# Second cross-attention: GpSimd waits for the landing of every four gathers of expert rows

## The chip, the cores and the metric

One core of a Trainium2 chip runs the whole program as one launch. The metric is the device time of one execution in microseconds (us), the median of three runs. One further execution was taken with the hardware profiler; all rows below come from that one, and times in it count from its first instruction.

## The reference, cut to what matters

Four residual steps on 2,048 tokens of 256 numbers (4 batches of 512): a sliding-window cross-attention, a mixture of 32 experts (8 per token, plus a shared one), a second cross-attention in another form, and a mixture of 8 experts (2 per token, plus shared ones).

```python
x = x + tanh(g_xattn[0]) * window_attention(layernorm(x), ctx, ctx)
x = x + tanh(g_ffn[0])   * moe_32_experts_top8(layernorm(x), ...)
x = x + tanh(g_xattn[1]) * similarity_attention(layernorm(x), ctx, ...)
x = x + tanh(g_ffn[1])   * moe_8_experts_top2(layernorm(x), ...)
```

The change touches the end of the second step. There each token's result is the sum of its eight experts' outputs, each times its weight: `out = sum_k w[t, k] * expert_output[t, k]`. The third step needs the finished `x` of a batch, since it begins with that batch's layer norm.

## The kernel before, in words

Tokens lie on partitions in 16 tiles of 128 (`TILES`), four to a batch (`TPB`). The step with 32 experts runs 80 pairs of blocks; each pair's output rows are stored by SyncE's queue to the HBM tensor `y_rows0` (L1246), sorted by expert. To bring the rows back into token order, GpSimd (POOL) issues indirect DMAs: for each tile eight gathers (`TOP0`), one for each of a token's experts, of 128 rows of 256 numbers, 128 KB each. This is `gathers(t)` in `pool_a1` (L2080 to L2086), and its gather is the instruction of L2084. The tile goes into one of three buffers (`yg0[:, t % CG]`, CG = 3), and each buffer has its own semaphore, `r1_yg[t % CG]`, which a gather raises by 16 when it has landed. From the fourth tile on, `gathers(t)` first waits until VectorE (DVE) has summed tile t - 3 (`r1["ca"]`, L2082), since the two share a buffer.

DVE sums a tile in `combine(t)` (L1965 to L1972): it waits for all eight gathers of the tile, then runs eight multiply-adds into `x`. Before that, GpSimd's first gather waits until all the stores of the 80 pairs have landed (L2089).

GpSimd has one more duty in this stage: `ln_rsqrt` (L729 to L734), the inverse root of the layer norm's variance, two short instructions (L732, L734). For the second cross-attention (n = 2) the one of batch b is written behind `gathers(4b + 4)` in GpSimd's program (L2090 to L2097), so batch b's layer norm waits until the gathers of the next batch's first tile have been issued. `ln_rsqrt(2, 3)` comes after the last gather. The ones with n = 3, for the norm of the step after, stand behind `gathers(9)` and `gathers(13)` and at the end.

DVE's order is written out by hand (L2043 to L2077): it sums tiles 0 to 3, then for each batch takes the norm's statistics (`ln_stats`, L722 and L726), waits for GpSimd's root, normalises (L739), and so on through the attention of the batch, with the sums of the next batch's four tiles spread among them: the first after `maximum_negated`, the next two after `features(b, 1)` and the first residual, the last at the batch's end. TensorE, ScalarE and DVE pass the batch on in one chain: transposes (L1816), scores (L1827), softmax, probabilities transposed (L1839), attended context (L1875), output (L1893), residual (L2039). The next batch's transposes wait for its layer norm.

SyncE's queue, once the last store is issued, starts four loads of 1.5 MB each, the weights of the last step (`load_routed1`, L1690, tile `wres`). The context for batches 2 and 3 is loaded during the attention of batches 0 and 1 (L1795, L1798).

Of the kernel before, what the change touches and what calls it, by code (L numbers as in the profile page):

```python
# [8 lines left out]
TILES = TOKENS // P  # L9
# [16 lines left out]
E0, TOP0, GROUPS0, TOPG0 = 32, 8, 8, 4  # L26
# [4 lines left out]
BLOCKS1 = TILES * TOP1 + E1 - 1  # L31
BLOCKS0 = TILES * TOP0 + E0
PAIRS0 = BLOCKS0 // 2
XG0, XG, YS, CG = 4, 4, 3, 3

ALU = mybir.AluOpType
# [23 lines left out]
def gated_xattn_moe_kernel(nc, x_in, kt_in, v_in, ctx_in, ctxt_in, consts_in, gates_in, rw0_in, w0_in,  # L60
                           wsim_in, w1row_in, bsim_in, wqv_in, bqv_in, rw1_in, rbias1_in, w1_in, out):
    ctx = ExitStack()
    with ctx:
# [3 lines left out]
        def sem(name):  # L67
            return ctx.enter_context(nc.semaphore(name))
# [272 lines left out]
        r1_yg = [sem(f"r1_y_gathered{i}_") for i in range(CG)]  # L341
# [387 lines left out]
        def ln_rsqrt(pool, n, b):  # L729
            ts = slice(TPB * b, TPB * b + TPB)  # L730
            pool.wait_ge(s_ln[n], 2 * b + 2)
            nc.gpsimd.tensor_scalar(varp[:, ts], meanvar[:, ts, 1], EPS, None, ALU.add).then_inc(s_lnp[n], 1)  # L732
            pool.wait_ge(s_lnp[n], 2 * b + 1)
            nc.gpsimd.tensor_tensor(rstd[:, ts], varp[:, ts], minus_half[:, :], ALU.pow).then_inc(s_lnp[n], 1)  # L734
# [58 lines left out]
        def moe0_tensor(pe):  # L793
# [76 lines left out]
            def rows_transposed(i):  # L870
                pe.wait_ge(r1_xg[i % XG0], 32 * (i // XG0 + 1))
                if i >= 2:
                    pe.wait_ge(r1["xt"], i - 1)
                for s in range(2):
                    for c in range(CH):
                        mm = pe.transpose(bank[i % 2][:, (2 * s + c) * P:(2 * s + c + 1) * P],  # L876
                                          xg0[:, i % XG0, s, c * P:(c + 1) * P], ident)
                mm.then_inc(r1["tr"], 1)
# [13 lines left out]
            def hidden_transposed(i):  # L892
                pe.wait_ge(r1["h"], i + 1)
                if i >= 2:
                    pe.wait_ge(r1["hs"], i - 1)
                elif i == 0:
                    pe.wait_ge(m.hh, 2 * BATCH)
                for s in range(2):
                    mm = pe.transpose(bank[4 + i % 2][:, s * P:(s + 1) * P], rhid0[:, i % 2, s, :], ident)
                mm.then_inc(r1["ht"], 1)  # L900

            def down(i, es):
                pe.wait_ge(r1["hs"], i + 1)
                if i >= 2:
                    pe.wait_ge(r1["ys"], i - 1)
                for s in range(2):
                    w = wres0[:, bass.ds(es[s] + SH0, 1), 2 * CH * FF:WCOLS].rearrange("p e d -> p (e d)")
                    mm = pe.matmul(bank[6 + i % 2][:, s * DIM:(s + 1) * DIM], rhidt0[:, i % 2, s, :], w,  # L908
                                   start=True, stop=True, skip_group_check=True)
                mm.then_inc(r1["y"], 1)  # L910
# [26 lines left out]
            was = None  # L937
            for i in range(PAIRS0):
                if 2 * i in (8, 16):
# [3 lines left out]
                if i:  # L943
                    hidden_transposed(i - 1)
                if i + 1 < PAIRS0:
                    rows_transposed(i + 1)
# [3 lines left out]
                was = es  # L950
            hidden_transposed(PAIRS0 - 1)
            down(PAIRS0 - 1, was)

        def moe0_scalar(act):
# [24 lines left out]
            def rows_by_token(t):  # L979
                act.wait_ge(r1["rh"], t + 1)  # L980
                if t >= 2:
                    act.wait_ge(r1["ids"], t - 1)
                nc.scalar.activation(rowt[:, t % 2], rowhot0[:, t % 2], ACT.Copy, scale=token[:, t:t + 1]).then_inc(r1["rt"], 1)
# [8 lines left out]
            def hidden_copy(i):  # L992
                act.wait_ge(r1["ht"], i + 1)
                if i >= 2:
                    act.wait_ge(r1["y"], i - 1)
                nc.scalar.activation(rhidt0[:, i % 2], bank[4 + i % 2][:, 0:2 * P].rearrange("p (s f) -> p s f", s=2),  # L996
                                     ACT.Copy).then_inc(r1["hs"], 1)

            def y_copy(i):
                act.wait_ge(r1["y"], i + 1)  # L1000
                if i >= YS:
                    act.wait_ge(r1_yst[i % YS], 16 * (i // YS))
                nc.scalar.activation(yb0[:, i % YS], bank[6 + i % 2][:, :].rearrange("p (s d) -> p s d", s=2),  # L1003
                                     ACT.Copy).then_inc(r1["ys"], 1)
# [15 lines left out]
            for t in range(TILES):  # L1020
                rows_by_token(t)
            for i in range(PAIRS0):
                if i:
                    hidden_copy(i - 1)
                routed_silu(i)
                if i:
                    y_copy(i - 1)
            hidden_copy(PAIRS0 - 1)
            y_copy(PAIRS0 - 1)
# [1049 lines left out]
        def pool_a1(pool):  # L2079
            def gathers(t):  # L2080
                if t >= CG:
                    pool.wait_ge(r1["ca"], t - CG + 1)  # L2082
                for k in range(TOP0):
                    nc.gpsimd.indirect_dma_start(  # L2084
                        out=yg0[:, t % CG, k, :], out_offset=None, in_=y_rows0,
                        in_offset=bass.IndirectOffsetOnAxis(ap=slot0[:, t, k:k + 1], axis=0)).then_inc(r1_yg[t % CG], 16)  # L2086

            for i in range(YS):
                pool.wait_ge(r1_yst[i], 16 * len(range(i, PAIRS0, YS)))  # L2089
            for t in range(TILES):  # L2090
                gathers(t)
                if t >= TPB and t % TPB == 0:
                    ln_rsqrt(pool, 2, t // TPB - 1)
                if t >= TPB and t % TPB == 1 and t // TPB >= 2:
                    ln_rsqrt(pool, 3, t // TPB - 2)
            ln_rsqrt(pool, 2, 3)
            ln_rsqrt(pool, 3, 2)  # L2097
# [80 lines left out]
        @block.gpsimd  # L2178
        def _(pool):
            attention_pool(pool)  # L2180
            moe0_pool(pool)
            pool_a1(pool)
            moe1_pool(pool)
# [57 lines left out]
```

## Time and profile before

| what | value |
|---|---|
| median of 3 runs | 1183.54 us (1180.12 to 1191.77) |
| the profiled execution's own time | 1194.44 us |
| its span, first to last instruction | 1192.7 us |
| busy in the span: TensorE / VectorE / ScalarE / GpSimd | 75% / 53% / 38% / 46% |
| granted TensorE clock, mean over the span | 0.879 of full speed |

Time outside the span is 1.7 us. The profiled execution was 10.9 us longer than the median of the others, so a duration read in the profile is set against 1194.44 us, and what is worked out from it is then put on the median. The rows name lines of the kernel file (L2084 is line 2084), engines, and tiles as output<-inputs; issuing a DMA counts as an instruction of its engine, its landing is told apart.

### The profile page before, as it was taken

The numbers are of one execution on the slowest core, as the hardware profiler recorded it, in microseconds if no ns is written. First come the engines' busy times: TensorE is split into PE (matmuls) and PEld (weight loads), VectorE is DVE, ScalarE is ACT, GpSimd is POOL, SyncE is SP. The second block draws the span as 40 slices with busy tenths as digits, with TensorE's granted clock in tenths as the row PEclk, the third lists the DMA queues.
The fourth block names the chain that finished last, engine by engine and source line by source line (L and its number), as shares of the span: only waits on it lengthen the run. The fifth ranks groups of instructions, "written<-read, shape, count | busy, mean of one in ns | idle before, by whom it ended". The sixth has DMA issues, their size and how long they took to land.

```text
span 1192.7 us, 18373 instructions
## 1 busy us (share of the span) xinstructions
PE 896.4 (75%) x5494; PEld 707.0 (59%) x5494; DVE 634.6 (53%) x1542; ACT 449.1 (38%) x940; POOL 548.1 (46%) x621
## 2 busy tenths in 40 slices
PE   3468888849769999999895038586678995999910
PEld 2457777747557777777674016263546784788810
DVE  6679999974844443333221335565634479333322
ACT  4569889943533333333232021303032431122200
POOL 7256656551345555555352775666201232323245
PEclk9789999976879999999998558787888999899965
DMA  8830000019125455555766633232103000232234
GB/s 247 209 85 2 0 0 0 1 53 385 72 71 151 147 147 145 150 146 146 234 121 187 226 97 115 86 104 71 36 1 97 27 1 5 75 89 89 74 96 131
DMA packets 65642, 122.88 MB, mean 103 GB/s; under 512 B 10176, under 2 KB 41408, under 8 KB 65440
## 3 DMA queue, kind: packets, MB, share of 16 engines
q1 hardware_dynamic: 48336, 74.84, 19.5%
q0 software_dynamic: 17232, 47.08, 15.1%
q8 instruction: 43, 0.70, 0.3%
q14 instruction: 31, 0.25, 0.1%
HBM read 80.59 MB, written 32.37 MB: 95 GB/s over the span
## 4 chain that ended last, share of the span: by engine, by line
PE 51%; DVE 22%; issue 7%; POOL 6%; ACT 5%; DMA 5%; SPq 2%; DVEq 0%; POOLq 0%; ACTq 0%
PE bank L887 13%; PE bank L1372 6%; PE bank L1893 4%; DVE ptl L611 4%; POOL yg L2084 3%; PE bank L1827 3%; PE bank L876 3%; PE bank L1393 3%; DVE rhid L1151 3%; DVE nmax L603 3%; PE bank L1875 3%; ACT rsil L990 2%; PE bank L1310 2%; PE bank L421 2%; DMA yg<-y_rows,slot 2%
## 5 line engine op out<-in xcount | busy, mean ns | idle before, releaser
L1223 POOL DMA_INDIRECT xg<-xn_rows,rowid x160 | 151.4, 946 | 156.6 <-PE bank L876 107.7
L887 PE MATMUL bank<-wres,xgt 128*128 x640 | 175.0, 397 | 8.8 <-DVE rhid L1151 2.3
L2084 POOL DMA_INDIRECT yg<-y_rows,slot x128 | 125.2, 978 | 74.2 <-issue 36.6
L887 PEld LDWEIGHTS bank<-wres,xgt 128*128 128x128 f32 x640 | 111.0, 193 | 48.6 <-issue 39.8
L1144 DVE COPY xgt<-bank 128x512 f32<-128x512 f32 x80 | 55.3, 691 | 147.1 <-PE bank L876 114.4
L539 ACT ACTIVATE prob<-bank,nmax 128x256 f32<-128x256 f32 x256 | 111.5, 510 | 8.1 <-DVE nmax L603 8.1
L421 PE MATMUL bank<-consts,prob 128*128 128x128 f32 x512 | 82.2, 284 | 36.9 <-DVE ptl L611 34.6
L603 DVE TENSOR_REDUCE nmax<-bank 128x2 f32<-128x512 f32 x128 | 87.6, 685 | 16.1 <-PE bank L408 15.5
L529 ACT ACTIVATE pth<-bank 128x512 f16<-128x512 f32 x128 | 80.1, 626 | 31.1 <-PE bank L421 30.8
L611 DVE TENSOR_TENSOR ptl<-bank,pth 128x512 f16<-128x512 f32 x128 | 87.1, 680 | 0.9 <-ACT pth L529 0.8
L908 PE MATMUL bank<-wres,rhidt 128*128 x320 | 83.3, 383 | 5.6 <-ACT rhidt L996 5.6
L421 PEld LDWEIGHTS bank<-consts,prob 128*128 128x128 f32 x512 | 56.6, 144 | 51.9 <-ACT prob L539 26.0
L1372 PE MATMUL bank<-wres,xgt 128*128 x312 | 84.0, 394 | 1.2 <-DVE xgt L1591 1.2
L1970 DVE SCALAR_TENSOR_TENSOR x<-yg,w,x 128x256 f32<-128x256 f32 x128 | 62.3, 486 | 39.5 <-DMA yg<-y_rows,slot 35.5
L655 POOL TENSOR_TENSOR qm<-qst,consts 128x512 fp32r<-128x512 f32 x64 | 68.3, 1097 | 21.7 <-ACT qst L471 21.7
L408 PE MATMUL bank<-kst,qm 128*128 (+1 forms) x256 | 77.4, 385 | 0.0
L1816 PE MATMUL bank<-consts,xn 128*128 128x128 f32 x32 | 7.8, 427 | 86.5 <-DVE xn L739 86.5
L1674 POOL DMA_INDIRECT xg<-xn_rows,rowid x39 | 37.0, 949 | 77.2 <-PE bank L1362 73.8
L908 PEld LDWEIGHTS bank<-wres,rhidt 128*128 128x128 f32 x320 | 61.2, 192 | 14.5 <-issue 6.3
L1003 ACT ACTIVATE yb<-bank 128x512 f32<-128x512 f32 x80 | 47.8, 597 | 47.4 <-PE bank L908 40.2
L405 PE MATMUL bank<-band,identb 128*128 (+1 forms) x128 | 50.9, 398 | 18.0 <-ACT prob L539 8.9
L990 ACT ACTIVATE rsil<-bank 128x256 f32<-128x256 f32 x80 | 30.7, 383 | 85.0 <-PE bank L887 85.0
(263 smaller groups left out, 1957.5 us busy)
## 6 DMA issues: line engine op xcount, KB each, us to landing
y_rows<-yb SPq DMA_DIRECT2D x80, 256.0 KB, 2.8
kst<-khl SPq DMA_DIRECT2D x32, 224.0 KB, 5.7
wres<-in_w SPq DMA_DIRECT2D x2, 3072.0 KB, 17.4
wres<-in_w SPq DMA_DIRECT2D x1, 6144.0 KB, 34.7
wres<-in_w SPq DMA_DIRECT2D x4, 1536.0 KB, 14.6
y_rows<-yb SPq DMA_DIRECT2D x39, 128.0 KB, 2.1
xn_rows<-xn SPq DMA_DIRECT2D x8, 512.0 KB, 4.9
xg<-xn_rows,rowid POOLq DMA_INDIRECT x199, 3.0
```

Source lines behind the costliest of these rows:

```text
L408: mm = pe.matmul(sp[:, hh * WIN:(hh + 1) * WIN], qm[:, par, hh, k, :], ks, start=False, stop=True, skip_group_check=True)
L421: mm = pe.transpose(bank[2 + (k + 1) % 2][:, hh * WIN + kb * P:hh * WIN + kb * P + P], prob[:, (k + 1) % 4, hh, kb * P:(kb + 1) * P], ident)
L529: nc.scalar.activation(pth[:, (k + 1) % 4], bank[2 + (k + 1) % 2][:, :].rearrange("p (a b) -> p a b", a=2), ACT.Copy).then_inc(s_pth, 1)
L539: e = nc.scalar.activation(prob[:, k % 4, hh, :], s_bank(k, par)[:, hh * WIN:(hh + 1) * WIN], ACT.Exp, bias=nmax[:, k % 4, hh:hh + 1])
L603: nc.vector.tensor_reduce(nmax[:, k % 4, :], s_bank(k, par)[:, :].rearrange("p (a b) -> p a b", a=2), AX_X, ALU.max, negate=True).then_inc ...
L611: nc.vector.tensor_tensor(ptl[:, k % 4], bank[2 + k % 2][:, :].rearrange("p (a b) -> p a b", a=2), pth[:, k % 4], ALU.subtract).then_inc(s ...
L655: nc.gpsimd.tensor_tensor(qm[:, par, hh, pairs], f32(qst[:, pairs, :]), m, ALU.mult).then_inc(s_qm, 1)
L887: mm = pe.matmul(bank[2 + i % 2][:, s * DIM:(s + 1) * DIM], xgt0[:, i % 2, s, c, :], w[:, c], start=(c == 0), stop=(c == CH - 1), skip_gro ...
L908: mm = pe.matmul(bank[6 + i % 2][:, s * DIM:(s + 1) * DIM], rhidt0[:, i % 2, s, :], w, start=True, stop=True, skip_group_check=True)
L1223: nc.gpsimd.indirect_dma_start(out=xg0[:, i % XG0, s, :], out_offset=None, in_=xn_rows0, in_offset=bass.IndirectOffsetOnAxis(ap=rowid0[:, ...
L1372: mm = pe.matmul(bank[2 + j % 2][:, u * DIM:(u + 1) * DIM], xgt[:, j % 2, c, :], w[:, c], start=(c == 0), stop=(c == CH - 1))
L2084: nc.gpsimd.indirect_dma_start(out=yg0[:, t % CG, k, :], out_offset=None, in_=y_rows0, in_offset=bass.IndirectOffsetOnAxis(ap=slot0[:, t, ...
```

## The change

After the fourth and after the eighth gather of each tile, GpSimd waits until all gathers of that buffer so far have landed, before it goes on. The last tile's eighth gather has no wait behind it, so there are 31 waits. Nothing else is changed.

```diff
@@ -31,6 +31,7 @@
 BLOCKS1 = TILES * TOP1 + E1 - 1
 BLOCKS0 = TILES * TOP0 + E0
 PAIRS0 = BLOCKS0 // 2
+REST = 4
 XG0, XG, YS, CG = 4, 4, 3, 3
@@ -2084,6 +2085,8 @@
                     nc.gpsimd.indirect_dma_start(
                         out=yg0[:, t % CG, k, :], out_offset=None, in_=y_rows0,
                         in_offset=bass.IndirectOffsetOnAxis(ap=slot0[:, t, k:k + 1], axis=0)).then_inc(r1_yg[t % CG], 16)
+                    if k % REST == REST - 1 and (t, k) != (TILES - 1, TOP0 - 1):
+                        pool.wait_ge(r1_yg[t % CG], 16 * (TOP0 * (t // CG) + k + 1))
```

## Rows read from the trace of the kernel before

**Rows 1.** The page: the chain that ended last, by line, share of the span.

```profile
PE bank L887 13%; PE bank L1372 6%; PE bank L1893 4%; DVE ptl L611 4%; POOL yg L2084 3%; PE bank L1827 3%; PE bank L876 3%; PE bank L1393 3%; DVE rhid L1151 3%; DVE nmax L603 3%; PE bank L1875 3%; ACT rsil L990 2%; PE bank L1310 2%; PE bank L421 2%; DMA yg<-y_rows,slot 2%
```

**Rows 2.** The chain in order of time, stage's entry: start us, us, what.

```profile
644.89 2.30 DMA y_rows<-yb
647.21 0.70 issue
...
697.27 0.94 POOL yg L2084
698.60 1.06 POOL rstd L734
```

**Rows 3.** Timeline of POOL: start us, us, engine line op [idle before <-releaser].

```profile
647.91 0.94 POOL L2084 DMA_INDIRECT yg<-y_rows,slot  x1 [22.92 <-DMA y_rows<-yb]
649.16 0.94 POOL L2084 DMA_INDIRECT yg<-y_rows,slot  x1 [0.30 <-issue]
...
724.95 0.94 POOL L2084 DMA_INDIRECT yg<-y_rows,slot  x1 [4.94 <-DVE x L1970]
...
738.15 0.94 POOL L2084 DMA_INDIRECT yg<-y_rows,slot  x1 [2.91 <-DVE x L1970]
...
747.03 0.95 POOL L2084 DMA_INDIRECT yg<-y_rows,slot  x1 [0.30 <-issue]
754.75 0.23 POOL L732 TENSOR_SCALAR varp<-meanvar 128x4 f32<-128x4 f32 x1 [6.78 <-DVE meanvar L726]
755.07 1.05 POOL L734 TENSOR_TENSOR rstd<-varp,minus_half 128x4 f32<-128x4 f32 x1
...
779.41 0.94 POOL L2084 DMA_INDIRECT yg<-y_rows,slot  x1 [1.35 <-DVE x L1970]
...
793.76 0.95 POOL L2084 DMA_INDIRECT yg<-y_rows,slot  x1 [4.14 <-DVE x L1970]
...
802.64 0.95 POOL L2084 DMA_INDIRECT yg<-y_rows,slot  x1 [0.30 <-issue]
809.13 0.23 POOL L732 TENSOR_SCALAR varp<-meanvar 128x4 f32<-128x4 f32 x1 [5.55 <-DVE meanvar L726]
```

**Rows 4.** Timeline of DVE: statistics of a batch (L726), sums of a tile (L1970).

```profile
695.64 0.38 DVE L726 BATCH_NORM_AGGREGATE meanvar<-stats 128x2 f32<-128x6 f32 x4
...
748.68 4.12 DVE L1970 SCALAR_TENSOR_TENSOR x<-yg,w,x 128x256 f32<-128x256 f32 x8
754.28 0.38 DVE L726 BATCH_NORM_AGGREGATE meanvar<-stats 128x2 f32<-128x6 f32 x4
...
803.07 4.12 DVE L1970 SCALAR_TENSOR_TENSOR x<-yg,w,x 128x256 f32<-128x256 f32 x8
808.66 0.38 DVE L726 BATCH_NORM_AGGREGATE meanvar<-stats 128x2 f32<-128x6 f32 x4
```

**Rows 5.** L2084, issue to landing: 640 to 668, 668 to 700, 700 to 760 us.

```profile
DMA to landing us min/median/max: 3.3/5.7/6.3
...
DMA to landing us min/median/max: 2.7/2.8/3.1
...
DMA to landing us min/median/max: 2.7/2.8/4.1
```

**Rows 6.** DMA issues by line (KB each, median us to landing): the weight loads.

```profile
wres<-in_w SPq DMA_DIRECT2D x4, 1536.0 KB, 14.6
```

**Rows 7.** Windows: us, busy PE, PEld, DVE, ACT, POOL, PEclk, DMA share, GB/s.

```profile
647.00:667.00 20.00, 0.00 (x0) 0.00 (x0) 3.90 (x8) 0.00 (x0) 14.52 (x16) 0.50 1.01 378
667.00:715.00 48.00, 11.60 (x24) 5.37 (x24) 19.17 (x49) 7.00 (x13) 37.03 (x39) 0.55 0.38 112
...
698.20:753.00 54.80, 40.73 (x133) 26.24 (x133) 27.13 (x68) 13.29 (x25) 32.79 (x35) 0.78 0.34 99
753.00:808.00 55.00, 38.71 (x133) 24.59 (x133) 32.28 (x90) 11.89 (x24) 34.24 (x36) 0.81 0.32 96
...
862.00:912.00 50.00, 40.81 (x151) 26.95 (x152) 17.41 (x56) 14.19 (x29) 2.54 (x4) 0.81 0.00 0
```

## The prediction, made before the changed kernel was run

> **What bounds the kernel now.** I read the page's chain first, then the chain in order of time around the gathers, then the timelines of GpSimd (POOL) and VectorE (DVE) side by side, then the landing times of the gathers, and last the windows.
>
> The chain names the gather of L2084 on POOL with 3% of the span, some 36 us [rows 1]. In order of time one sees where: the last store lands at 647.2, and from 647.91 to 698.2 the chain is POOL alone, gather after gather, up to the root of the first batch's layer norm at 698.60 [rows 2]. These are 40 gathers, tiles 0 to 4, each starting 1.25 us after the one before: 0.94 of issuing and 0.30 between [rows 3]. DVE had the first batch's statistics ready at 696.02 (695.64 + 0.38) [rows 4], so POOL came 2.2 us after it: this entry is bound by POOL's issuing, not by the data, whose landing overlaps the next issues.
>
> From the root of batch 0 on, the chain goes through TensorE, ScalarE and DVE, one batch every 53 to 55 us, and POOL is beside it. There it waits: 4.94 and 2.91 us for DVE to free a buffer, and 6.78 us for the statistics of batch 1; in the next batch 1.35, 4.14 and 5.55 [rows 3]. So POOL has slack at each batch's end, but of one size that can be counted.
>
> **What the change adds.** No instruction is moved or removed and no transfer changes; 31 waits are added on POOL. Behind each of them stands the next gather of POOL's queue, and behind the waits that follow gathers 4, 8, 9, 12 and 13 the root of a layer norm, for which DVE waits, and behind DVE the whole attention of that batch.
>
> *One wait.* Without it the next gather starts 1.25 us after the fourth gather's start. With it, it starts when the fourth gather has landed, plus the restart. Landing takes 2.8 us from the start of the issue where nothing else moves, and 5.7 in the first 20 us [rows 5]. There the DMA engines are full (share 1.01, 378 GB/s from 647 to 667, then 0.38) [rows 7], because the four weight loads, 14.6 us each in the median, run beside the gathers [rows 6]. The restart of POOL after a gather's own landing is not in the trace. The low bound is the 0.30 us between two gathers with no wait [rows 3], the high one the 0.70 from the last store's landing to the first gather, where three waits stand in a row [rows 2]; a gain is excluded, since the smallest landing of all, 2.7, is already over the 1.25 that the next start is away. I take 0.4, near the low end, since one wait stands here and not three. So a wait costs 2.8 + 0.4 - 1.25 = 1.95 us, or 5.7 + 0.4 - 1.25 = 4.85 beside the weight loads. A wait with the root behind it costs 2.2: the root would start about 1.0 after the fourth gather's start, and now starts 3.2 after it.
>
> *The entry.* The first group starts at 647.91, its fourth gather at 651.7, and it lands at 657.4; the second runs from 657.8 and lands at 667.2, just where the loads end. So two waits at 4.85, seven at 1.95 and the tenth, in front of the root, at 2.2: 9.7 + 13.65 + 2.2 = 25.6 us. Nothing covers it. DVE's statistics move by the seven waits ahead of tile 3's last landing, 9.7 + 5 x 1.95 = 19.5, to 715.5, and POOL comes to the root's main instruction at 698.60 + 25.6 = 724.2, now some 8 us after DVE. The root is late by 25.6.
>
> *Batch 0 to batch 1.* Counted from the end of the root (699.66) [rows 2], POOL has issued tile 8's last gather at 747.98, 48.3 us later, and 4.64 + 2.61 = 7.25 of that is waiting for DVE beyond the usual 0.30 [rows 3]. Its own work is 41.1. The eight waits add 7 x 1.95 + 2.2 = 15.9, and 0.5 for the landings beside the context loads (up to 4.1 us) [rows 5]: 57.4. The waits for DVE are gone then: POOL would come to them 8.3 and 12.2 us later than it did without those pauses, which were 4.6 and 7.25 in sum. The statistics of batch 1 are ready 55.0 after the root (754.28 + 0.38) [rows 4], and the root followed 0.1 later. So POOL is 2.3 us late: its slack of 6.8 is used up.
>
> *Batch 1 to batch 2.* From 756.12 to 803.59 are 47.5, less 1.05 + 3.84 of waiting: 42.6 of its own, with the extra root behind tile 9 [rows 3]. Eight waits, two with a root behind them: 6 x 1.95 + 2 x 2.2 + 0.5 = 16.6. Sum 59.2, against statistics at 52.9 (809.04) [rows 4] and a root at 53.0: 6.2 late. POOL has become the bound of this batch. The sums on DVE do not: tile 11 would be landed some 44.8 after the root and is summed at 46.95 (803.07), tile 7 at 43.0 and 49.0 (748.68) [rows 4].
>
> *Batch 2 to batch 3 and after.* The last tiles are 13 to 15, the last gather has no wait behind it, and the root of batch 3 has no fifth tile ahead of it; POOL idles before it. Nothing is late. What follows, the last step, moves as a whole; the weights that it needs are loaded 250 us ahead.
>
> Sum: 25.6 + 2.3 + 6.2 = 34.1 us. By the ends of the restart (26 waits count, 10 + 8 + 8): 31.5 at 0.30, 41.9 at 0.70. Against the profiled execution's own time that is 1194.4 + 34.1 = 1228.5; it was 10.9 over the median of the plain runs, so on the median 1183.5 + 34.1 = 1217.6 us.
>
> **A rule weighed.** The row for a gather's landing is 2.8 us alone, 5.7 beside the weight loads [rows 5]. The Trainium skill ("DMA: Bandwidth & Descriptors", Anatomy of one DMA) gives about 2.0 us fixed plus bytes over 436 GB/s, here an estimate of 2.3 us for 128 KB, whatever runs beside it. By it a wait would cost 1.45 and the whole change some 16 us. The trace does not agree: its smallest landing is 2.7. The same page (Latency and other measured facts) has the fixed part grow with the load on HBM, and in that direction the 5.7 agrees with it.
>
> **The rivals.**
> - *Only the entry is paid, 25.6 us, 1209 us.* The later waits would have to fit into POOL's slack, which needs some 1.3 us a wait in batch 1 (10.4 over 8). For it: POOL idles at every batch's end now [rows 3]. Against: 2.7 as the smallest landing gives 1.75 even with the shortest restart.
> - *Landings get shorter, some 16 us, 1200 us.* With at most four gathers in flight, landing could fall to the 2.3 us that the last store needs [rows 2], so that a wait costs 1.45 beside loads or not: entry 9 x 1.45 + 1.7 = 14.8, batch 1 on time (41.1 + 11.9 = 53.0 against 55.1), batch 2 late by 1.7 (42.6 + 12.1 = 54.7). Against: at 1.25 apart and 2.8 to land, only two or three are in flight already.
> - *Heavier, about 45 us, 1228 us.* The loads also hold up the third group (2.9 more) and the restart is 0.70: 41.9 + 2.9.
> - *Not slower: the TensorE clock gives it back.* In the four batches TensorE is busy 40.7, 38.7, about 38.7 and 40.8 us, 158.9 in sum, at a granted clock of 0.78 to 0.81 between its 1.2 and 2.4 GHz levels [rows 7]. If the longer idle ahead of them let it run at 1.0 throughout, that would be 158.9 x 0.2 = 32 us, nearly the whole price: 1186 us. It decides only if almost all four batches run so. Against: TensorE is already idle some 50 us ahead of the first batch, and the stretch that follows has 0.55, then 0.78 [rows 7]; idle time is not followed by a faster clock here.
> - *The change does nothing, 1183.5 us:* the waits would have to be met when POOL reaches them, which the landing of 2.7 and more against 1.25 excludes.
>
> **How the numbers follow.** Forecast 0.80, entry only 0.08, heavier 0.05, shorter landings 0.04, clock 0.02, nothing 0.01. All but the last two are slower by more than 1% (11.8 us, about what a measurement of this kernel can tell from no change): 0.97. The last two I put as 0.02 within 1% and 0.01 faster, should the clock also gain in the last step. The range: its low end is the entry alone less the 3.4 us that the fastest run lies under the median, 1206; its high end the dearest restart, 1225.4, plus half of the 8.2 us that the slowest run lies above it, 1229. That leaves out the shorter landings, the clock and the change without effect, and part of the runs' own spread, under 2 in 10.
>
> **What the changed profile would show.** On POOL, groups of four gathers 1.25 apart, with idle of about 2.25 us (0.30 + 1.95) between groups, put down to the landing of `yg`; the first two of these gaps near 5.2. The first root near 724, the second near 783 (755.07 + 27.9), with its wait put down to a landing and not to DVE's statistics, the third near 843 (809.13 + 34.1), the fourth 34 later than before and waiting for DVE's statistics again. No POOL wait for DVE's sums in the batches. Wrong if gaps are under 1.6 or over 2.7, if the second and third root still wait for the statistics, if the landing of single gathers has moved, or if TensorE's busy time in a batch differs by more than 2 us.

## The result and the profile after

The changed kernel takes 1213.58 us in the median (1208.13 to 1217.98, 10 runs), the kernel before 1183.19 (1177.46 to 1191.77, 10 runs): 30.4 us more, ratio 1.0259 (95% interval 1.0224 to 1.0293). The forecast was 1217.6, 34.1 us more.

The profiled execution of the changed kernel has a span of 1213.5 us, 20.8 more than before's. That is not the change alone: its first gather starts at 637.92 us, 10.0 earlier than before's at 647.91 [rows 3], after work that the change doesn't touch. So the stage is read from its own first gather.

The page's chain, by line, answers to [rows 1]:

```profile
PE bank L888 13%; DMA yg<-y_rows,slot 7%; POOL yg L2085 6%; PE bank L1373 6%; DVE ptl L612 4%; PE bank L877 3%; PE bank L1394 3%; DVE rhid L1152 3%; DVE nmax L604 2%; ACT rsil L991 2%; PE bank L1311 2%; PE bank L1894 2%; PE bank L422 2%; PE bank L1828 1%; PE bank L900 1%
```

The landing of `yg` has gone from 2% to 7% of the chain and its issuing from 3% to 6%, while the output's matmuls (L1893 before, L1894 now) fell from 4% to 2%: work of GpSimd (POOL) stands where TensorE's stood.

The chain in order of time, in the entry (start us, us, what), shows one wait taken apart:

```profile
661.38 2.78 DMA yg<-y_rows,slot
...
668.17 2.65 DMA yg<-y_rows,slot
670.82 0.26 issue
671.08 1.07 POOL yg L2085
```

The fourth gather of a group starts at 668.17, has landed 2.65 us later, and the next gather starts 0.26 after that. From start to start 2.91 us have passed instead of 1.25. At every wait of this chain with a gather behind it, the restart is 0.25 to 0.27 us.

POOL's timeline (start us, us, engine line op, [idle before <-releaser]), which answers to [rows 3]:

```profile
637.92 0.94 POOL L2085 DMA_INDIRECT yg<-y_rows,slot  x1 [22.82 <-DMA y_rows<-yb]
...
647.72 0.94 POOL L2085 DMA_INDIRECT yg<-y_rows,slot  x1 [5.11 <-DMA yg<-y_rows,slot]
...
657.30 1.15 POOL L2085 DMA_INDIRECT yg<-y_rows,slot  x1 [4.91 <-DMA yg<-y_rows,slot]
...
664.42 0.94 POOL L2085 DMA_INDIRECT yg<-y_rows,slot  x1 [2.09 <-DMA yg<-y_rows,slot]
...
712.01 0.24 POOL L733 TENSOR_SCALAR varp<-meanvar 128x4 f32<-128x4 f32 x1 [1.91 <-DMA yg<-y_rows,slot]
712.34 1.05 POOL L735 TENSOR_TENSOR rstd<-varp,minus_half 128x4 f32<-128x4 f32 x1
...
769.44 0.23 POOL L733 TENSOR_SCALAR varp<-meanvar 128x4 f32<-128x4 f32 x1 [1.95 <-DMA yg<-y_rows,slot]
...
809.00 0.95 POOL L2085 DMA_INDIRECT yg<-y_rows,slot  x1 [4.04 <-DMA yg<-y_rows,slot]
...
829.55 0.23 POOL L733 TENSOR_SCALAR varp<-meanvar 128x4 f32<-128x4 f32 x1 [1.85 <-DMA yg<-y_rows,slot]
...
883.96 0.23 POOL L733 TENSOR_SCALAR varp<-meanvar 128x4 f32<-128x4 f32 x1 [12.12 <-DVE meanvar L727]
```

Two gaps of some 5 us, then gaps of 1.8 to 2.2 but for one of 4.04; the roots of batches 0, 1 and 2 now wait for a landing, only that of batch 3 still waits for DVE's statistics. The pauses for DVE's sums between the gathers are gone. DVE's statistics (L727) are ready ahead of the root each time but the last:

```profile
703.83 0.38 DVE L727 BATCH_NORM_AGGREGATE meanvar<-stats 128x2 f32<-128x6 f32 x4
...
766.68 0.38 DVE L727 BATCH_NORM_AGGREGATE meanvar<-stats 128x2 f32<-128x6 f32 x4
...
825.65 0.38 DVE L727 BATCH_NORM_AGGREGATE meanvar<-stats 128x2 f32<-128x6 f32 x4
```

At 704.2, 767.1 and 826.0, against roots at 712.0, 769.4 and 829.6: POOL is 7.8, 2.4 and 3.5 us behind.

Issue to landing in us, in the stretches 637 to 657 and 657 to 712 (answering to [rows 5]), and who waits for gathers in the whole run (us in total, times):

```profile
DMA to landing us min/median/max: 5.6/5.7/6.0
...
DMA to landing us min/median/max: 2.7/2.8/2.9
...
POOL yg L2085: 61.2, 26
DVE x L1971: 53.7, 4
POOL varp L733: 9.4, 5
```

All 31 waits stall: 26 in front of a gather and 5 in front of a root. Landings are what they were.

The stage in pieces, from the first gather to the first root's first instruction, then root to root, and from the last root to the load that begins the next step (`wraw`, which stands on the chain), in us from the timelines and chains. Each row is one profiled execution, and the last column is the sum:

| kernel | entry | batch 0 to 1 | 1 to 2 | 2 to 3 | 3 to load | stage |
|---|---|---|---|---|---|---|
| before | 50.3 | 56.5 | 54.4 | 54.3 | 48.6 | 264.1 |
| changed | 74.1 | 57.4 | 60.1 | 54.4 | 50.2 | 296.2 |
| waits at tiles 0 to 4 | 74.1 | 55.2 | 54.9 | 54.8 | 48.7 | 287.7 |
| the same, second trace | 74.2 | 55.2 | 54.9 | 54.8 | 48.7 | 287.7 |
| waits at tiles 5 to 15 | 50.4 | 57.3 | 59.6 | 54.6 | 48.7 | 270.5 |
| wait for the tile before | 50.5 | 55.1 | 54.8 | 54.7 | 48.6 | 263.6 |
| wait every second gather | 91.5 | 71.6 | 73.0 | 62.5 | 46.5 | 345.1 |
| changed, weight loads late | 67.9 | 57.3 | 58.9 | 54.9 | 48.7 | 287.8 |
| changed, root between groups | 67.3 | 56.9 | 58.5 | 58.5 | 48.7 | 289.9 |
| waits at tiles 9 to 12 | 50.3 | 55.3 | 59.4 | 54.3 | 50.1 | 269.3 |
| wait every eighth gather | 62.5 | 54.3 | 54.4 | 54.4 | 50.2 | 275.9 |
| before, root between groups | 48.1 | 54.6 | 54.6 | 54.6 | 48.7 | 260.6 |

The changed kernel's stage is 32.1 us longer: 23.8 in the entry, 0.9, 5.7 and 0.1 in the batches and 1.6 behind the last root. One caution on the second column: from batch 0 to batch 1 the trace of before took 56.5 us, at a granted TensorE clock of 0.78 and with TensorE busy for 40.7 us [rows 7]. The traces that have no wait in that batch, or only waits already met, and the root in its place (tiles 0 to 4 twice, the tile before, tiles 9 to 12) took 55.1 to 55.3, at 0.81 and with 39.2 to 39.5 us busy; with a wait every eighth gather, where no root is late, it is 54.3. So the 0.9 there is set against a slow batch; against those traces the changed kernel's batch 0 to 1 is 2.1 to 2.4 us longer.

### The profile page after: what moved, and what is told of

Same layout as the page of the kernel before. It is cut to its first block, busy times and chain, and to the rows that moved or that the text cites. A ratio compares the mean times of both kernels' runs of the same rounds, so it can differ in the third digit from the quotient of the medians.

```text
span 1213.5 us, 18386 instructions
## 1 busy us (share of the span) xinstructions
PE 890.4 (73%) x5494; PEld 701.2 (58%) x5494; DVE 633.4 (52%) x1542; ACT 448.9 (37%) x940; POOL 548.4 (45%) x621
## 4 chain that ended last, share of the span: by engine, by line
PE 44%; DVE 20%; DMA 11%; issue 10%; POOL 9%; ACT 4%; SPq 2%; DVEq 0%; POOLq 0%; ACTq 0%
PE bank L888 13%; DMA yg<-y_rows,slot 7%; POOL yg L2085 6%; PE bank L1373 6%; DVE ptl L612 4%; PE bank L877 3%; PE bank L1394 3%; DVE rhid L1152 3%; DVE nmax L604 2%; ACT rsil L991 2%; PE bank L1311 2%; PE bank L1894 2%; PE bank L422 2%; PE bank L1828 1%; PE bank L900 1%
## 5 line engine op out<-in xcount | busy, mean ns | idle before, releaser
L1145 DVE COPY xgt<-bank 128x512 f32<-128x512 f32 x80 | 55.3, 691 | 146.9 <-PE bank L877 114.4
L604 DVE TENSOR_REDUCE nmax<-bank 128x2 f32<-128x512 f32 x128 | 87.6, 685 | 16.4 <-PE bank L409 15.9
L1971 DVE SCALAR_TENSOR_TENSOR x<-yg,w,x 128x256 f32<-128x256 f32 x128 | 62.1, 486 | 57.7 <-DMA yg<-y_rows,slot 53.7
L530 ACT ACTIVATE pth<-bank 128x512 f16<-128x512 f32 x128 | 80.0, 625 | 31.5 <-PE bank L422 31.2
L1817 PEld LDWEIGHTS bank<-consts,xn 128*128 128x128 f32 x32 | 6.3, 223 | 117.4 <-issue 81.1
L1920 ACT ACTIVATE enc<-bank 128x512 f32<-128x512 f32 x8 | 4.8, 597 | 173.0 <-PE bank L1817 173.0
L1004 ACT ACTIVATE yb<-bank 128x512 f32<-128x512 f32 x80 | 47.8, 597 | 48.6 <-PE bank L909 40.2
```

The costliest lines, as they stand in the source:

```text
L530: nc.scalar.activation(pth[:, (k + 1) % 4], bank[2 + (k + 1) % 2][:, :].rearrange("p (a b) -> p a b", a=2), ACT.Copy).then_inc(s_pth, 1)
L604: nc.vector.tensor_reduce(nmax[:, k % 4, :], s_bank(k, par)[:, :].rearrange("p (a b) -> p a b", a=2), AX_X, ALU.max, negate=True).then_inc ...
```

## The experiments

All edits are to the changed kernel's `gathers(t)`, unless said otherwise.

**Waits at tiles 0 to 4 alone**, measured twice.

```diff
-                    if k % REST == REST - 1 and (t, k) != (TILES - 1, TOP0 - 1):
+                    if k % REST == REST - 1 and t <= TPB:
```

> Waits behind tiles 0 to 4 only, 10 of the 31. Theory (the waits ahead of the first root stand on the path, each at landing plus restart less 1.25 us; later ones use up GpSimd's slack): the first root comes 23 to 24 us later than in the kernel before, counted from the first gather, and the later root-to-root distances are those of before (56.5, 54.4, 54.3): +23.7 us, ratio 1.020. Rival (every wait costs the same, 30.4 / 31): +9.8 us, ratio 1.008. Rival (only waits beside the weight loads count, two of them): +9.4 us.

Ratio 1.0266 (1.0207 to 1.0326), above what its own trace gives: the stage is 23.5 us longer, which is 2.0%. So it was run again:

> The kernel with waits behind tiles 0 to 4 only, once more with more rounds, since its first measurement (ratio 1.0266, 1.0207 to 1.0326) and its trace (stage 23.5 us longer, which is 1.020) lie apart. Theory: ratio 1.020, the trace's stage again 23 to 24 us longer. Rival (the entry's waits cost more in unprofiled runs than in the profiled one): ratio 1.025 or more.

Ratio 1.0200 (1.0170 to 1.0229), stage again 23.6 longer. The second measurement agrees with the trace. Of the four runs of the first, two took 1203 and 1204 us, like the second's 1203 to 1207; the other two took 1212 and 1218, at a granted clock of 0.876 and 0.877 instead of 0.883. Why is not known. The roots in the first of the two traces (POOL's timeline):

```profile
710.77 0.24 POOL L733 TENSOR_SCALAR varp<-meanvar 128x4 f32<-128x4 f32 x1 [1.86 <-DMA yg<-y_rows,slot]
766.01 0.23 POOL L733 TENSOR_SCALAR varp<-meanvar 128x4 f32<-128x4 f32 x1 [8.39 <-DVE meanvar L727]
...
820.91 0.23 POOL L733 TENSOR_SCALAR varp<-meanvar 128x4 f32<-128x4 f32 x1 [7.15 <-DVE meanvar L727]
```

The first root waits for a landing, the next two again for DVE: once the entry is over, POOL has its slack back, and the later distances are 55.2, 54.9 and 54.8. Ten waits of 31 cost about three quarters of the whole change.

**Waits at tiles 5 to 15 alone.**

```diff
-                    if k % REST == REST - 1 and (t, k) != (TILES - 1, TOP0 - 1):
+                    if k % REST == REST - 1 and t > TPB and (t, k) != (TILES - 1, TOP0 - 1):
```

> Waits behind tiles 5 to 15 only, 21 of the 31. Theory: the entry is that of before (50.3 us from the first gather to the root), the root of batch 1 comes about 1 us late, that of batch 2 a further 4 to 6, batch 3 on time: +5 to +7 us, ratio 1.005. Rival (every wait costs the same): +20.6 us, ratio 1.017. Rival (only the entry is paid): 0.

Ratio 1.0066 (1.0041 to 1.0092), 7.8 us of 1179; the stage is 6.3 longer, 0.8 from batch 0 to 1 (2.0 to 2.2 against the traces without the slow batch) and 5.2 from 1 to 2. Twenty-one waits cost a quarter of what the ten of the entry do by the stage and a third by the ratio, but not nothing, so both rivals fall. With the second measurement of the entry, the two ratios add up to that of the change, 2.00 + 0.66 = 2.66% against 2.59%.

```profile
745.89 0.23 POOL L733 TENSOR_SCALAR varp<-meanvar 128x4 f32<-128x4 f32 x1 [1.85 <-DMA yg<-y_rows,slot]
...
805.50 0.23 POOL L733 TENSOR_SCALAR varp<-meanvar 128x4 f32<-128x4 f32 x1 [1.86 <-DMA yg<-y_rows,slot]
...
860.07 0.23 POOL L733 TENSOR_SCALAR varp<-meanvar 128x4 f32<-128x4 f32 x1 [11.08 <-DVE meanvar L727]
```

**Waits at tiles 9 to 12 alone**, read from its trace.

```diff
-                    if k % REST == REST - 1 and (t, k) != (TILES - 1, TOP0 - 1):
+                    if k % REST == REST - 1 and 9 <= t <= 12:
```

> Waits behind tiles 9 to 12 only, 8 of the 31. Theory: all root-to-root distances as before except that from batch 1 to batch 2, 54.4 us before, which becomes 58 to 60, GpSimd going without a pause. Rival (hidden in GpSimd's slack, as 8 waits behind tiles 5 to 8 nearly are): 54.4.

From batch 1 to batch 2 59.4 us, the other distances between roots 55.3 and 54.3: these eight waits alone make POOL the bound of that batch. Tiles 5 to 8 alone were not tried; with the waits of tiles 5 to 15 the root of batch 1 comes after 57.3 us, against 55.1 to 55.3 in the four traces named below the table and 56.5 in that of before.

```profile
744.15 0.23 POOL L733 TENSOR_SCALAR varp<-meanvar 128x4 f32<-128x4 f32 x1 [8.39 <-DVE meanvar L727]
...
803.54 0.23 POOL L733 TENSOR_SCALAR varp<-meanvar 128x4 f32<-128x4 f32 x1 [1.86 <-DMA yg<-y_rows,slot]
```

**As many waits, but for the tile before.**

```diff
-                    if k % REST == REST - 1 and (t, k) != (TILES - 1, TOP0 - 1):
-                        pool.wait_ge(r1_yg[t % CG], 16 * (TOP0 * (t // CG) + k + 1))
+                    if k % REST == REST - 1 and t:
+                        pool.wait_ge(r1_yg[(t - 1) % CG], 16 * TOP0 * ((t - 1) // CG + 1))
```

> As many waits at the same places (30), but each waits for the tile before, whose gathers landed at least 4 issues earlier. Theory (what costs is the landing just issued): 0 us, gathers 1.25 us apart as before, ratio 0.998 to 1.002. Rival (the wait instruction itself, or GpSimd's queue being emptied by any wait on a DMA's semaphore, costs): some 0.3 us or more for each of the 10 waits of the entry, +3 us or more; were it the whole cost, +30.

Tile 0 has no tile before it, so its two waits are left out and one stands behind the last gather: the entry has eight waits, not the ten of the expectation, and the second wait of a tile asks for what the first has already seen. Ratio 0.9991 (0.9970 to 1.0013), entry 50.5 us. The gather behind the first wait starts 1.26 us after the one ahead of it:

```profile
663.77 0.95 POOL L2085 DMA_INDIRECT yg<-y_rows,slot  x1 [0.30 <-issue]
665.03 0.95 POOL L2085 DMA_INDIRECT yg<-y_rows,slot  x1 [0.30 <-issue]
```

A wait that is met when it is reached costs nothing that shows; what costs is the landing of the gather just issued. The Trainium skill ("DMA: Bandwidth & Descriptors", Rules for kernel authors) says to issue a DMA early and wait on its semaphore late, so that the fixed cost overlaps; here the trace agrees, with 4 issues between the gather and its wait as late enough, even beside the weight loads.

**A wait behind every second gather.**

```diff
-REST = 4
+REST = 2
```

> A wait behind every second gather, 63 waits. Theory, with the same cost of a wait (1.70 us, 4.7 beside the weight loads) and GpSimd's slack counted once: entry +43, batch 1 +14 to 15, batch 2 +17 to 19, batch 3 +6 (the last tiles' sums wait for their landings): +80 us, ratio 1.068. Rival (cost in proportion to the number of waits): 63 x 0.98 = +62 us, ratio 1.052. Rival (landing gets shorter with fewer gathers in flight, to 2.3): some +55.

Ratio 1.0738 (1.0707 to 1.0768), 87 us; the stage is 81.0 longer, entry 41.2, then 15.1, 18.6 and 8.2, and 2.1 less behind the last root. Twice the waits cost over two and a half times as much, as POOL's slack can be spent only once. The stage fits the expected 80 us; the ratio lies above the expected 1.068, and where the other 6 us of the medians arise is not shown. The landing doesn't get shorter with two gathers in flight:

```profile
DMA to landing us min/median/max: 2.6/2.8/5.9
```

**A wait behind every eighth gather.**

```diff
-REST = 4
+REST = 8
```

> A wait behind every eighth gather only, 15 waits. Theory: entry 4.8 + 3 x 1.70 + 1.9 = +12 us, batches 1 and 2 within GpSimd's slack (four waits of 1.7, 7 us against 7 and 5 of slack plus the pauses for DVE): +12 us, ratio 1.010. Rival (cost in proportion to the number of waits): 15 x 0.98 = +14.7 us, ratio 1.0124; told apart by the root-to-root distances, which stay at 56.5 and 54.4 by the theory.

Ratio 1.0129 (1.0078 to 1.0179), which fits both; the root-to-root distances decide. They are 54.3, 54.4 and 54.4, none late, and the roots wait for DVE:

```profile
754.89 0.23 POOL L733 TENSOR_SCALAR varp<-meanvar 128x4 f32<-128x4 f32 x1 [6.16 <-DVE meanvar L727]
...
809.32 0.23 POOL L733 TENSOR_SCALAR varp<-meanvar 128x4 f32<-128x4 f32 x1 [4.85 <-DVE meanvar L727]
```

The entry takes all: 12.2 us longer for five waits.

**The weight loads later.** In SyncE's program, the load waits until all tiles are summed:

```diff
-            load_routed1(sp)
             context_load(sp, 2)
             context_load(sp, 3)
+            sp.wait_ge(r1["ca"], TILES)
+            load_routed1(sp)
```

> The changed kernel, with the four weight loads issued only when the last tile has been summed. Theory: the first two groups land like the others, 2.8 us, so their gaps fall from about 5 us to 2.05 and the first root comes 17.5 to 18 us later than before instead of 23.7: 6 us less than the changed kernel, +24 us against before, ratio 1.021. Rival (the first landings are long because the rows were just stored, or because they are the first): gaps of 5 us stay, +30 us, ratio 1.026.

Ratio 1.0193 (1.0159 to 1.0228); the entry is 17.6 us longer than before's, 6.2 less than in the changed kernel. The interval leaves out the rival's 1.026. The two long gaps are gone from POOL's timeline:

```profile
646.46 0.94 POOL L2085 DMA_INDIRECT yg<-y_rows,slot  x1 [2.05 <-DMA yg<-y_rows,slot]
...
653.22 1.16 POOL L2085 DMA_INDIRECT yg<-y_rows,slot  x1 [2.07 <-DMA yg<-y_rows,slot]
```

So the landing of 5.7 us is the weight loads', not that of first gathers.

**The root between the two groups of a tile.**

```diff
                     if k % REST == REST - 1 and (t, k) != (TILES - 1, TOP0 - 1):
                         pool.wait_ge(r1_yg[t % CG], 16 * (TOP0 * (t // CG) + k + 1))
+                    if k == 3 and t >= TPB and t % TPB == 0:
+                        ln_rsqrt(pool, 2, t // TPB - 1)
...
-                if t >= TPB and t % TPB == 0:
-                    ln_rsqrt(pool, 2, t // TPB - 1)
```

> The changed kernel, with the root of each batch between the two groups of tile 4b + 4 instead of behind both. Theory: the first root comes 7 us earlier (one group and its wait less ahead of it), about 17 us later than before; from root to root GpSimd has the same work, so batches 1 and 2 stay late by 1 and 4 to 6 us, and DVE's sums in batches 1 and 2 may come 3 us late: +21 to +24 us, ratio 1.018 to 1.020. Rival (lateness in the batches comes only from the root's place behind the last wait): +17 us, ratio 1.014.

Ratio 1.0235 (1.0190 to 1.0281). The first root does come 6.8 us earlier, 67.3 instead of 74.1, but the stage is 25.8 us longer than before's, more than the 21 to 24 expected: batch 1 to 2 takes 58.5 and batch 2 to 3, which was on time, 58.5 too. From root to root POOL has as much to issue as before, and the second half of the tile now comes behind the root, so DVE waits for the last gathers that it sums in batches 1 and 2:

```profile
813.21 4.15 DVE L1971 SCALAR_TENSOR_TENSOR x<-yg,w,x 128x256 f32<-128x256 f32 x8 [2.13 <-DMA yg<-y_rows,slot]
...
872.72 4.13 DVE L1971 SCALAR_TENSOR_TENSOR x<-yg,w,x 128x256 f32<-128x256 f32 x8 [3.45 <-DMA yg<-y_rows,slot]
```

Against the changed kernel the root's new place gains 6.8 us in the entry, 0.5 and 1.6 in the next two pieces, and loses 4.1 in the piece from batch 2 to 3: 4.9 gained up to the last root. The two ratios, 1.0235 and 1.0259, can't be told apart.

**The same in the kernel before**, without waits: the same lines moved.

> The kernel before, without any wait, with the root of each batch between the fourth and the fifth gather of tile 4b + 4. Theory: GpSimd pauses for the first batch's statistics and the first root comes with them, 2.2 us earlier (48.2 us after the first gather instead of 50.3); the later roots follow the statistics as before, so the stage is 2.2 us shorter, ratio 0.998, faster than both kernels but near what a measurement can tell. Rival (the second half of tile 4b + 4, now behind the root, makes DVE's sums late): same or slower, ratio 1.000 or more.

Ratio 0.9989 (0.9970 to 1.0008): no difference that can be measured; the interval holds the theory's 0.998 as well as no change. The trace has the first root 2.2 us earlier, at the moment of the statistics, and the whole stage 3.5 shorter, of which 1.9 lie from batch 0 to 1, where the trace of before was slow:

```profile
687.01 0.24 POOL L732 TENSOR_SCALAR varp<-meanvar 128x4 f32<-128x4 f32 x1 [2.70 <-DVE meanvar L726]
```

## Why the prediction came out as it did

**The bound of the entry: as forecast.** POOL's issuing sets it, and nothing covers a wait there. Shown by the run with tiles 0 to 4 alone: 23.5 and 23.6 us of stage in its two traces for ten waits, and the roots that follow wait for DVE again.

**The size of a wait: too large.** The term was landing plus restart less spacing, 2.8 + 0.4 - 1.25 = 1.95. It measured 2.65 + 0.26 - 1.25 = 1.66 in the wait shown above, and over the seven such waits of the entry, by their gaps of 1.97 to 2.09 less the usual 0.30, 1.67 to 1.79. The term that was mis-sized is first the restart: put at 0.4, with a lower bound of 0.30 taken from POOL's own spacing without a wait, it turned out at 0.26, under that bound. The rest is the landing, 2.65 to 2.78 where the chain shows it, instead of 2.8. Beside the weight loads a wait was put at 4.85; the two gaps less the usual 0.30 give 4.81 and 4.61. So the entry was forecast at 25.6 and is 23.8.

**Batch 0 to 1: 2.3 forecast, 0.9 measured.** From the end of the root (713.39) POOL comes to the next at 769.44, 56.0 us later where 57.4 was worked out: the eight waits took 14.4 us instead of the 16.4 that they were put at with the context loads, while the gathers themselves took 0.5 longer to issue than in before (32.0 against 31.5 in sum). It is 2.4 us behind DVE's statistics all the same, since these came sooner after the root too, 53.7 us instead of 55.0. The 0.9 is what is left of two errors, the waits too dear and before's batch slow; against the traces without the slow batch, 2.1 to 2.4 us were lost, and that this is near 2.3 is luck, since the two errors about cancel.

**Batch 1 to 2: 6.2 forecast, 5.7 measured.** 58.8 us of POOL's (770.80 to 829.55) where 59.2 was worked out. Here one wait was dearer than thought, with a gap of 4.04, ahead of the gather at 809.00, and made up for most of what the others cost less. Its gather took 4.89 us to land, and a context load of 512 KB had been issued 2.1 us ahead of it (SyncE's timeline, then the chain):

```profile
801.78 0.35 SPq L1799 DMA_DIRECT2D traw<-in_ctx  x1
803.86 4.89 DMA yg<-y_rows,slot
```

The prediction had put 0.5 us on all such landings of a batch, and its sign of being wrong, a gap over 2.7, is met here once. That the load is the cause is not shown by a run of its own. That this batch is bound by POOL is shown by the waits at tiles 9 to 12 alone.

**Batch 2 to 3: on time, as forecast**, 54.4.

**Behind the last root: nothing forecast, 1.6 measured.** There TensorE's busy time, answering to [rows 7], is larger. Windows of the changed kernel (us, busy PE, PEld, DVE, ACT, POOL, PEclk, DMA share, GB/s):

```profile
711.00:768.00 57.00, 39.38 (x133) 25.06 (x133) 28.66 (x75) 13.07 (x25) 33.30 (x34) 0.80 0.31 92
768.00:828.00 60.00, 41.04 (x133) 26.36 (x133) 31.71 (x87) 12.00 (x24) 34.22 (x36) 0.76 0.30 88
...
882.50:934.10 51.60, 42.39 (x151) 28.10 (x152) 17.41 (x56) 14.28 (x29) 2.54 (x4) 0.78 0.00 0
```

In batch 0 it is 1.3 us less than before (40.7), in batch 1 2.3 more (38.7), beyond the 2 that the prediction gave as a sign of being wrong, in batch 3 1.6 more (40.8). The granted clock goes with it: 0.80, 0.76 and 0.78 where it was 0.78, 0.81 and 0.81. In batch 1 POOL's lateness hides it; in batch 3 it is on the path. It is not tied to the waits: the run with waits at tiles 5 to 15, the same as the changed kernel's there, has 48.7 behind the last root, close to before, while the one with waits at tiles 9 to 12 alone has 50.1 and the one with a wait every eighth gather 50.2. So these 1.6 us are not shown to belong to the change.

**The sum** was 34.1; the stage gives 32.1 and the medians 30.4. Without the 1.6 behind the last root the stage gives 30.5, so what was summed came out 3.6 too high, 1.8 of it in the entry; that 32.1 lies nearer to the forecast is luck.

**The rivals.** Only the entry is paid: fell, 0.66% with 21 waits outside it. Shorter landings: fell, 2.6 at the least and 2.8 in the median even with two gathers in flight. The estimate of 2.3 us by the Trainium skill's formula ("DMA: Bandwidth & Descriptors", Anatomy of one DMA) is short of every landing of these gathers in the traces, 2.6 and more. Heavier: fell, the third group was not held up (landing 2.8 to 2.9), and the restart lies beyond the other end, at 0.26. The clock: fell, the measured 1213.6 is far from its 1186; one batch gained 1.3 us of TensorE's time by it, two lost 3.9; but the ground on which it was turned down, that idle time is not followed by a faster clock here, is not shown either way (below). No effect: fell, all 31 waits stall.

## What to carry to other kernels

A wait for the landing of the transfer just issued costs its landing and restart less the spacing of the issues, here about 1.7 us, and it costs that in full where the issuing engine sets the pace and nothing while that engine has slack; so count the slack by stage and spend it once. The same wait one group later is free. A short duty queued behind such waits inherits their lateness. Moving it ahead brought the first root 6.8 us forward here, but the queue had as much to issue as before, and 4.1 us were lost again where its gathers then came too late for DVE.

## What the runs showed of the hardware that was not expected

Beside the four weight loads a gather of 128 KB took 5.7 us to land in the median whether gathers followed each other without a stop (before) or went four or two at a time (5.6 to 6.0 and 5.6 to 5.9): their number in flight made no difference that shows, and with the loads moved away the first gathers landed in 2.6 to 3.0.

TensorE's granted clock behind the last root, counted from the root itself, was 0.82 in the kernel before and with the waits at tiles 0 to 4, 0.79 in the changed kernel and with a wait every eighth gather, and 0.86 with a wait every second gather, where TensorE had been idle 17.75 us ahead of it:

```profile
938.90 1.97 PE L1817 MATMUL bank<-consts,xn 128*128 128x128 f32 x8 [17.75 <-DVE xn L740]
```

The piece behind the last root took 48.6, 48.7, 50.2, 50.2 and 46.5 us. So a longer idle was followed by a faster batch once. But in the other four the idle ahead of it was the same, 9.73 us, at 0.82 as at 0.79, and with the root between the groups 13.27 us of idle were followed by 0.82 and 48.7 us. The idle right ahead of the batch alone does not account for the clock, and the cause stays open.
